# Experts one half of the tokens at a time, with the second attention begun among them, and value products five times a batch

## The diff under test

Products with values are made for three key tiles at a time (0 to 2, 3 to 5, 6 to 8, then 9 and 10, then 11 and 12 inside the next batch), with five buffers of `probs` in place of two; the 32 products for maxima are spread between them, and run 10 ahead. The experts are walked in 16 steps, eight for the first half of the tokens and eight for the second, and each step loads its expert's weights anew. Keys, values, stacked keys, the first half of the queries and the maxima of the second attention's first batch are placed among these steps. The ones are written by GpSimd in place of the DMA, and the bias of the values is added where ScalarE copies the transposed output, in place of a product and eight additions at the start.

```diff
+PBUFS = 5
+EARLY = 10
...
+        def pbuf(b, t):
+            return (13 * b.number + t) % PBUFS
+        def ahead_of_row(b):
+            return EARLY - 1 if 1 <= b.number < B - 1 else 0
+        def slot(b, u):
+            return (UNITS + 1) * (B * b.L + b.number) + u - (u < ahead_of_row(b - 1))
+        def row_slot(b):
+            return (UNITS + 1) * (B * b.L + b.number) + UNITS + ahead_of_row(b)
+        def units_at(b, k):
+            start = b.number == 0
+            units = (2 * k, 2 * k + 1) if start and k < EARLY else (EARLY + k,)
+            pairs = [(b + 1 + u // UNITS, u % UNITS) for u in units]
+            return [(n, u) for n, u in pairs if n.exists()]
...
-            for n in range(2):
-                sp.dma_start(arena[QROWS:SROWS, n * HALF:n * HALF + HALF], a["ones"]).then_inc(d_ones, 16)
...
+            if L == 0:
+                sp.wait_ge(s_xnT, 2 * LN_OF["x0"] + 1)
+                for g, chunks in ((0, range(1)), (1, range(1, NCH))):
+                    for j in chunks:
+                        sp_stack(sp, b0, j)
+                    sp.wait_ge(s_qs, g + 1)
+                    compact(sp, g)
+                for j in range(NCH):
+                    sp_ctx(sp, b0 + 2, j)
+            else:
+                sp.wait_ge(m_dn, 2 * E_)
...
-            nc.tensor.matmul(ps[:, MX, 0:D], b_v[L][:, 0:1].broadcast_to([128, 128]), w_o[L][:, :],
-                             start=True, stop=True).then_inc(s_vbp, 1)
...
+            else:
+                pe.wait_ge(m_y, STEPS)
...
+                    def values(*ts):
+                        for t in ts:
+                            pe_PV(pe, b, t)
...
+                    maxima(0)
+                    scores(0)
+                    if b.off and not first:
+                        pe_onT(pe, b2 - 2)
+                    if b.off and first and L:
+                        pe_q(pe, 1, 1, bank=PREP)
+                    maxima(1)
+                    scores(1)
+                    maxima(2)
+                    keys(0)
+                    maxima(3, 4)
+                    if not (first and b.off == 0):
+                        pe_PV(pe, b - 1, 11)
+                        pe_PV(pe, b - 1, 12)
+                    maxima(5)
+                    scores(2)
+                    maxima(6)
+                    scores(3)
+                    maxima(7)
+                    next_values(0, 0)
+                    maxima(8)
+                    next_values(0, 1)
+                    maxima(9)
+                    scores(4)
+                    maxima(10)
+                    scores(5)
+                    maxima(11)
+                    keys(1)
+                    maxima(12, 13)
+                    values(0, 1, 2)
+                    maxima(14, 15)
+                    next_values(1, 0)
+                    scores(6)
+                    maxima(16)
+                    next_values(1, 1)
+                    maxima(17)
+                    scores(7)
+                    maxima(18)
+                    scores(8)
+                    maxima(19)
+                    keys(2)
+                    maxima(20, 21)
+                    values(3, 4, 5)
+                    maxima(22, 23)
+                    scores(9)
+                    next_values(2, 0)
+                    maxima(24)
+                    next_values(2, 1)
+                    maxima(25)
+                    values(6, 7, 8)
+                    maxima(26)
+                    keys(3)
+                    maxima(27)
+                    scores(10)
+                    maxima(28)
+                    scores(11)
+                    maxima(29)
+                    next_values(3, 0)
+                    maxima(30)
+                    scores(12)
+                    if (b + 1).exists():
+                        pe_mrow(pe, b + 1)
+                        pe.wait_ge(s_V, nth(4, b + 1, 3))
+                    if first and L and b.off == 0:
+                        pe_ln(pe, LN_OF["x1"], 1, bank=PREP)
+                    if not first:
+                        if b.off:
+                            pe_oproj(pe, b2 - 2)
+                        else:
+                            pe_heads_x(pe, b2 - 2)
+                    maxima(31)
+                    values(9, 10)
+                    if last and b.off:
+                        pe.wait_ge(s_x, nth_pair(b2 - 2))
...
-            wait(ac, s_PV, nth(13, b, t - 2))
-            nc.scalar.activation(probs[0:KT[t], buf_of(b, t), :].rearrange("k (a c) -> k a c", a=2),
+            wait(ac, s_PV, nth(13, b, t - PBUFS))
...
-            nc.scalar.activation(o_T[:, :], ps[:, PREP, 0:128], ACT.Copy).then_inc(s_onT, 1)
+            nc.scalar.activation(o_T[:, :], ps[:, PREP, 0:128], ACT.Identity, bias=b_v[b.L][:, 0:1]).then_inc(s_onT, 1)
...
+        KEYS_AT = (1, 4, 7, 9)
+        VALUES_AT = (3, 6, 8, 10)
...
+        def pool_ones(po, L, n):
+            nc.gpsimd.memset(arena[QROWS:SROWS, n * HALF:n * HALF + HALF], ONES_BF).then_inc(s_ones, 1)
+            po.wait_ge(s_ones, 2 * L + n + 1)
...
+            for s in range(STEPS):
+                e, n = s % E_, s % 2
+                if s == 0:
+                    sp.wait_ge(g_arena, 1)
+                wait(sp, m_w, s - 1)
+                sp.dma_start(w_1[n], at(flat1, e * (D * HID), D * HID).rearrange("(c h) -> c h", h=HID)).then_inc(d_w1[n], 16)
+                wait(sp, m_dn, s - 1)
+                sp.dma_start(w_2[n], at(flat2, e * (D * HID), D * HID).rearrange("(h c f) -> h c f", h=128, c=HC)).then_inc(d_exp[n], 16)
+                sp.dma_start(b_1[n][:, :], at(flatb, e * HID, HID).rearrange("(h c) -> h c", c=HC)).then_inc(d_exp[n], 16)
+                if s == 4:
+                    sp.wait_ge(g_b2, 1)
+                    for j in range(NCH):
+                        sp_stack(sp, Bt(1, 0, 0), j)
+                if s == 9:
+                    for j in range(NCH):
+                        sp_ctx(sp, Bt(1, 0, 2), j)
...
+            def up(s):
+                half, n = s // E_, s % 2
+                pe.wait_ge(m_w, s + 1)
+                if s % E_ == 0:
+                    wait(pe, m_h, 4 * (s - 1) + c + 1)
+                    for k, (w, x) in enumerate(((1, 0), (0, 1), (0, 0))):
+                                                x_r[:, x, 512 * half:512 * half + 512], start=(k == 0), stop=(k == 2))
+                    if s >= MAX_FROM:
+                        pe_max(pe, b0, 8 * (s - MAX_FROM) + c, banks=(2, 3))
+            def down(s):
+                n = s % 2
+                pe.wait_ge(m_h, 4 * (s + 1))
+                pe.wait_ge(d_exp[n], 32 * (s // 2) + 32)
+                wait(pe, m_y, s - 1)
+                        last = nc.tensor.matmul(ps[:, n, 128 * t:128 * t + 128], hT[n][:, c, 128 * t:128 * t + 128],
+                    if t == 3:
+                        last.then_inc(m_dn, 1)
+                    if MAX_FROM <= s + 1 < STEPS:
+                        pe_max(pe, b0, 8 * (s + 1 - MAX_FROM) + 4 + t, banks=(2, 3))
+                    if s == STEPS - 1 and t == 1:
+                        pe_mrow(pe, b0)
+            def keys_and_values(s):
+                if s in (2, 3):
+                    pe.wait_ge(m_y, 1)
+                    pe_K(pe, b0, s, s)
+                if s in (4, 5):
+                    pe.wait_ge(s_kf, nth(4, b0, s - 2))
+                    pe_V(pe, b0, s - 4, s - 2)
+                if s == 6:
+                    for j in (2, 3):
+                        pe.wait_ge(s_V, nth(4, b0, j - 2))
+                        pe_V(pe, b0, j, j)
+                if s in (7, 8):
+                    pe.wait_ge(s_V, nth(4, b0, s - 5))
+                    pe_K(pe, b0 + 1, s - 7, s - 5)
+                if s in (9, 10):
+                    pe.wait_ge(s_kf, nth(4, b0 + 1, s - 8))
+                    pe_K(pe, b0 + 1, s - 7, 3)
+            for s in range(STEPS):
+                up(s)
+                if s == 1:
+                    pe.wait_ge(g_sel, 1)
+                    for t in range(TILES):
+                        last = nc.tensor.transpose(ps[0:E_, t // 4, 128 * (t % 4):128 * (t % 4) + 128],
+                                                   g_w[:, t, :], ident)
+                    last.then_inc(g_selTp, 1)
+                    pe.wait_ge(g_selT, 1)
+                    for t in range(TILES):
+                        last = nc.tensor.matmul(ps[:, 2 + t // 4, 128 * (t % 4):128 * (t % 4) + 128],
+                                                selT[:, 128 * t:128 * t + 128], b_2[:, :], start=True, stop=True)
+                    last.then_inc(g_b2, 1)
+                if s == E_ + 1:
+                    pe.wait_ge(s_kf, nth(4, b0 + 1, 0))
+                    pe_ln(pe, LN_OF["x1"], 0, bank=2)
+                if s:
+                    down(s - 1)
+                if s == E_ + 1:
+                    pe_q(pe, 1, 0, bank=2)
+                keys_and_values(s)
+            down(STEPS - 1)
```

(228 more changed lines are left out.)

258 lines of the change are left out of this document (103 added, 155 removed).

## What the kernel has to compute

```python
x = x + xattn0(ctx, ctx, layernorm(x))          # 16 heads, 64 queries, 1601 keys, in each of 16 batches
x = x + linear_attention(layernorm(x))
x = x + moe(layernorm(x))
x = x + xattn1(layernorm(x), ctx, ctx, mask)    # the same sizes as xattn0
x = x + gaussian_attention(layernorm(x))
x = x + bit_ffn(layernorm(x))

# xattn: softmax(q @ k.T / sqrt(8)) @ v, k and v projected from ctx (1601 x 128 for each batch); then @ Wo + bo
# moe: 8 experts, all computed for all 1024 tokens, top 2 kept by their weight:
gate_probs = softmax(x @ Wg + bg)
h = gelu(einsum('bsf,efh->bseh', x, W1) + b1)   # 128 -> 512
expert_out = einsum('bseh,ehf->bsef', h, W2) + b2
return einsum('bsef,bse->bsf', expert_out, selected)
```

## Baseline

| | |
|---|---|
| median of 3 runs | 1226.88 us |
| profiled execution, its time | 1226.19 us |
| profiled execution, its span | 1224.4 us |
| TensorE busy | 1086.8 us (89%) |
| VectorE busy | 840.5 us (69%) |
| ScalarE busy | 816.6 us (67%) |
| GpSimd busy | 612.3 us (50%) |
| mean DMA rate | 97 GB/s |
| share of the chain that ended last: TensorE | 78% |

### Its profile

How to read it: one execution, slowest core, us unless ns; L and a number is a source line. 1 busy time by engine, 2 the same in 40 slices (tenths; PEclk the granted TensorE clock), 3 DMA queues, 4 the chain that set the end, 5 groups by cost and what they waited for, 6 DMA issues and landing times.

```text
span 1224.4 us, 34177 instructions
## 1 busy us (share of the span) xinstructions
PE 1086.8 (89%) x14149; PEld 775.6 (63%) x14150; DVE 840.5 (69%) x1748; ACT 816.6 (67%) x1166; POOL 612.3 (50%) x564
## 2 busy tenths in 40 slices
PE   4599999999999997669997599999999999995644
PEld 2277777777777764349994277777777777764523
DVE  4677777777777766572117677777777777847567
ACT  3288888887888765343443288888788888774645
POOL 3767767776767600131104666777775777401400
PEclk9699999999999998879999699999999999996666
DMA  5864545445445440011114854544454544300000
GB/s 149 169 142 123 133 127 133 122 126 130 130 125 132 105 114 2 2 44 35 35 27 108 160 138 126 133 129 124 121 135 123 138 123 126 83 2 1 1 1 18
DMA packets 143467, 119.27 MB, mean 97 GB/s; under 512 B 47624, under 2 KB 128656, under 8 KB 143248
## 3 DMA queue, kind: packets, MB, share of 16 engines
q1 hardware_dynamic: 143312, 117.08, 38.1%
HBM read 34.66 MB, written 0.52 MB: 29 GB/s over the span
## 4 chain that ended last, share of the span: by engine, by line
PE 78%; DVE 9%; ACT 3%; SPq 3%; DMA 2%; issue 2%; POOL 2%; POOLq 0%; ACTq 0%; DVEq 0%
PE ps L441 18%; PE ps L415 16%; PE ps L429 15%; PE ps L395 7%; PE ps L389 5%; PE ps L1149 5%; PE ps L1137 3%; DMA arena<-k_parts 2%; SPq L292 2%; PE ps L456 1%; PE ps L378 1%; ACT probs L589 1%; PE ps L349 1%; DVE arena L1471 1%; POOL arena L1411 1%
## 5 line engine op out<-in xcount | busy, mean ns | idle before, releaser
L670 DVE TENSOR_REDUCE row_max<-ps 128x1 f32<-128x401 f32 (+1 forms) x1024 | 577.1, 573 | 160.1 <-PE ps L415 138.4
L589 ACT ACTIVATE probs<-ps 128x1024 f32<-128x1024 f32 (+1 forms) x416 | 425.7, 1023 | 91.0 <-PE ps L429 81.0
L415 PE MATMUL ps<-arena,q_max 96*128 96x401 bf16 (+1 forms) x1024 | 349.9, 346 | 19.2 <-DMA arena<-k_parts 14.1
L441 PE MATMUL ps<-probs,v_sb 128*18 128x128 f32 x6656 | 263.0, 276 | 0.7 <-ACT probs L589 0.7
L429 PE MATMUL ps<-q_cur,arena 112*128 112x128 bf16 (+1 forms) x3328 | 256.6, 220 | 0.0
L429 PEld LDWEIGHTS ps<-q_cur,arena 112*128 112x128 bf16 (+1 forms) x3328 | 219.4, 99 | 37.0 <-issue 10.4
L765 POOL TENSOR_TENSOR k_rest<-k_rest,k_parts 128x512 f32<-128x512 f32 (+1 forms) x128 | 122.2, 955 | 167.2 <-ACT k_rest L573 166.2
L441 PEld LDWEIGHTS ps<-probs,v_sb 128*18 128x18 f32 x6656 | 146.5, 97 | 82.2 <-issue 71.3
L415 PEld LDWEIGHTS ps<-arena,q_max 96*128 96x128 bf16 x1024 | 101.9, 100 | 131.1 <-issue 104.8
L603 POOL TENSOR_TENSOR ctx_r<-ctxT,ctx_r 128x512 fp32r<-128x512 f32 x84 | 107.1, 1276 | 136.0 <-ACT ctx_r L597 136.0
L395 PE MATMUL ps<-w_v,ctxT 128*128 128x128 f32 (+1 forms) x832 | 129.3, 276 | 3.4 <-ACT v_sb L582 3.4
(11 more groups left out here) (238 smaller groups left out, 1029.4 us busy)
## 6 DMA issues: line engine op xcount, KB each, us to landing
arena<-k_parts SPq DMA_DIRECT2D x576, 128.0 KB, 2.7
ctxT<-in_ctx SPq DMA_DIRECT2D x96, 256.0 KB, 3.0
arena<-in_w SPq DMA_DIRECT2D x16, 256.0 KB, 2.9
arena<-k_parts SPq DMA_DIRECT2D x192, 16.2 KB, 1.9
q_compact<-q_parts SPq DMA_DIRECT2D x24, 128.0 KB, 2.4
arena<-in_ones SPq DMA_DIRECT2D x4, 400.2 KB, 10.3
ctxT<-in_ctx SPq DMA_DIRECT2D x32, 32.5 KB, 2.2
x_tok<-in_x SPq DMA_DIRECT2D x1, 512.0 KB, 4.3
```

The lines of the kernel that those rows point to most:

```text
L415: nc.tensor.matmul(ps[:, max_bank(u, ahead), 0:n], q_max[b.par][:, p, :, :], k_stack[b.par][0:QROWS, p, c0:c0 + n], start=True, stop=True) ...
L441: last = nc.tensor.matmul(ps[32 * j:32 * j + VW, PVB, 128 * s:128 * s + 128], v_sb[b.par][0:KT[t], t, p, :], probs[0:KT[t], buf_of(b, t), ...
L589: nc.scalar.activation(probs[0:KT[t], buf_of(b, t), :].rearrange("k (a c) -> k a c", a=2), SC[buf_of(b, t)][0:KT[t], :, :], ACT.Exp).then_ ...
L670: nc.vector.tensor_reduce(row_max[:, j, p:p + 1], ps[:, max_bank(u, ahead), 0:MAX_PART[j][1]], axis=AX.X, op=ALU.max).then_inc(s_red, 1)
```

## Timing with the edit

New time over old: 0.9951, so close to no change.

The changed kernel took 1220.92 us (median of 20 runs, 1217.64 to 1227.08) against 1227.33 us of the kernel before (20 runs, 1222.13 to 1232.03). The ratio is 0.9951, with a 95% interval of 0.9936 to 0.9965: 6 us faster, where 48 were forecast. The profiled execution has a span of 1219.2 us.

A forecast was written before the change was run, and what follows sets the result against it. TensorE was taken to set the pace in the two attentions, until ScalarE is near. 1226.9 - 38 (attentions) - 8 (experts to second attention) - 2 (beginning) gave about 1179 us, range 1150 to 1208.

The forecast's parts named there:

- 38 us were forecast: Both attentions: 51 us saved by fewer switches in 32 batches, less 13 us of waits, leaves 38.
- TensorE sets the pace, and switches into and out of value products cost about 0.2 us: Attentions: TensorE busy 374.6 of 376 us; five groups for 13 save eight switches, 1.6 us a batch, 51 us.
- Waits for ScalarE's bursts cost 0.4 us a batch, 13 us: Attentions: ScalarE's exponentials come in bursts between key and value copies in fixed order; charged 0.4 us a batch, 13 us.
- From the experts to the second attention a net gain of 8 us: Experts' end to second attention: 49 us shrink to some 8, less 13, 15 and 5 us given back; net 8.
- The gain was forecast at 41: Last expert's end to second attention's first products: of 49 us, mostly stacking keys by DMA, only some 8 stay.
- The cost was forecast at 33: Given back: about 13 us of products among the experts, some 15 for late weights, about 5 for GpSimd's ones.
- The late weights behind the 24 transfers: Experts: 24 stacking transfers stand in the one queue ahead of step 5's weights; some 15 us given back.
- The 5 us for GpSimd's writing of ones: Experts: GpSimd writes ones before it splits weights; about 5 us given back.
- products and ones: Experts: about 13 us of products now among them and about 5 us for GpSimd's writing of ones.
- The beginning of the kernel, net 2 us: Kernel's start: dropped transfers and additions and GpSimd's writing of ones about cancel; 2 us gain counted.
- each attention would gain in all of its batches: Both attentions: 1.6 us saved and 0.4 us of waits charged in each of 32 batches, leaving 38 us.

## Looking back

### Why the prediction was wrong

The main cause of the measured outcome is a gain paid back. Making the value products in five groups a batch instead of 13 is worth 53 us: with this alone undone the changed kernel took 1272.9 us instead of 1220.9. But the change brought three waits that have nothing to do with the grouping, together worth 30.5 us: expert weights queued behind a block of 24 DMA transfers, a wait of GpSimd for queries that are read much later, and a VectorE copy held up at the start. With the three moved out of the way the kernel took 1189.8 us. The rest of the change, without these waits, cost 17 us net: the new order of the products within a batch and slow first batches, less what the second attention's early beginning gave over what the experts paid. So 6 us were left of 53.

The forecast of 1179 us missed by 42. By the starts of products in the two traces, 34 of these lie in the two attentions, where 38 us were forecast and 4 came; another 8 lie between the experts and the second attention, where 8 were forecast and about 0.4 came.

- **TensorE sets the pace, and switches into and out of value products cost about 0.2 us.** Right. Eight switches fewer were counted at 51 us and are worth 53 (0.22 us each). The distances between starts in eight steady batches agree: value products took 6.32 us a batch instead of 7.24, maxima 5.89 instead of 6.33 and scores 6.09 instead of 6.26, together 1.5 us less. Value products are column tiled (18 columns of weights, four side by side), the products around them are not. The Trainium skill says that TensorE drains at such a change: "Mode switching requires drain" (TensorEngine Tiling (Array Packing), Key Properties). The trace agrees that a group pays once, with 0.57 us for a group of one key tile and 1.44 for one of three, so about 0.43 for each further tile. The change of type alone, f32 beside bf16, does not cost it: four value projections, which are f32 over the full width, take 0.44 us between two maxima, 0.11 each, and 32 products of their form in an unbroken row among the experts take 3.57 us, 0.11 each as well.
- **Waits for ScalarE's bursts cost 0.4 us a batch, 13 us.** The engine was the wrong one, and the size somewhat small. With the grouping undone the new order takes 26.82 us a batch against 26.15 of the old one, 0.67 more; in the changed kernel itself the 1.5 us gained a batch shrink to 1.1. TensorE waited for ScalarE's exponentials for 5.1 us in the whole program, but 9.2 us in 26 places for VectorE's row maxima. The repeated one is a wait of 0.3 us a batch, behind value projections (3.31 us a batch with it, 2.95 before), where VectorE now gathers the maxima in the middle of its reductions and TensorE's next maximum finds no free bank. Why the undone grouping shows 0.67 and not 0.4 was not isolated.
- **From the experts to the second attention a net gain of 8 us.** It was about 0.4: 39.2 us gained at the beginning, 38.7 paid among the experts. The gain was forecast at 41, from 49 us between the experts' last product and the attention's first that shrink to 8. But the 49 were counted from the wrong product: 32 more, to 649.2 us, belong to the last expert, so 45.6 us stood there, and they shrank to 6.1. The cost was forecast at 33. The late weights behind the 24 transfers were put at 15 us of it and are 16 by the run that spreads these transfers over four steps (1205.6 us). The 5 us for GpSimd's writing of ones, however, did not delay a weight: its 5.4 us end at 540.7, the weights behind it are split by 543.3, and the step that needs them starts at 545.0. The underestimated term is what now lies among the experts: 38.7 less 16 leaves 23 us, where 18 had been counted for products and ones. The last four steps, which now hold maxima too, went from 6.3 to 7.8 us each.
- **The beginning of the kernel, net 2 us.** The first scores came 0.9 us earlier, because a new wait ate the rest. VectorE's copy that widens the pair mask took 5.9 us ahead of the first layer norm; placed behind it, it takes 0.7, and the first scores come 6.8 us earlier.
- **The step that failed most: each attention would gain in all of its batches.** The 23 steady batches gained 24.5 us, 1.07 each, near the 1.2 forecast. The first ones lost: the first two of the first attention 3.9 us, the first three of the second 18.3. These five were to give 6 us and cost 22, which is 28 of the 42 us missed. About 10 us are GpSimd's wait for queries that are first read for batch 8: moved later, the kernel took 1210.6 us. In the second batch of the second attention TensorE waits 2.8 us for a row maximum while VectorE, from 728.4 to 731.9 us, splits the second half of the queries, work that stood ahead of this attention before. The likely reason for what remains is that the first batch now has 42 maxima to make instead of 32, while in the first attention VectorE is busy 24.06 of its 30.03 us and the granted clock is 0.84 (0.92 before). These last two were read from the traces only, not tested.

The range of 1150 to 1208 treated the waits of the newly placed work as small corrections to the gain. Of the 30.5 us that three of them cost, the forecast had the 16 for late weights; the other 14 and the slow first batches it had at nothing.

### What to carry to other kernels

Grouping column tiled products was worth what the switches cost (53 us, 51 forecast), and this could be read from the distances between starts of a trace before it was built: entry and exit, times the number of switches saved. Ahead of a change that moves one stage into another, list for each in-order engine and for the DMA queue what stands behind each newly placed instruction; here a block of 24 transfers, a wait placed several batches too early, and one copy cost 30.5 us together, more than half of the gain. Price the first batches of a pipeline apart from the steady ones: they take the work that was moved. A wait belongs where its data is read first, not where it used to be free.

### What the runs showed of the hardware that was not expected

Some VectorE operations wait until a GpSimd write to SBUF is over, others do not. VectorE and GpSimd at the beginning of the changed kernel, and VectorE with the copy placed behind the layer norm:

```profile
5.45 0.81 DVE L1954 CAST ident_bf<-consts 128x128 bf16<-128x128 f32 x1 [5.45 <-DMA x_tok<-in_x]
6.09 0.17 DVE L1955 MEMSET ones<- 128x128 f32 x1
6.31 5.90 DVE L1956 CAST own_wide<-consts 16x1024 bf16<-16x1024 f32 x1
```

```profile
0.74 10.92 POOL L901 MEMSET arena<- 16x6404 f32 x2 [0.29 <-POOLq L2060]
```

```profile
6.24 0.81 DVE L373 BATCH_NORM_STATS2 st<-x_tok 128x6 f32<-128x128 f32 x4
...
9.40 2.92 DVE L383 TENSOR_SCALAR probs<-x_tok,mv,rstd 128x128 f32<-128x128 f32 x4
...
13.58 0.69 DVE L1963 CAST own_wide<-consts 16x1024 bf16<-16x1024 f32 x1
```

GpSimd's two writes of ones take 5.43 us each, and the second lasts until 11.66 us. The copy begins at 6.31, just behind the start of the second write, and ends at 12.21, though it takes 0.69 without it. The first cast, 0.23 us in the kernel before, takes 0.81 and ends as the first write does. With the copy placed behind the layer norm, the layer norm's scaling waits in its place: four operations take 2.92 us instead of 1.12 and end at 12.32. VectorE's statistics do not wait: they run beside the second write and take 0.81 us, as before. The Trainium skill has the rule (SBUF — State Buffer, SBUF: two separate sides): the port pair that the two engines share "is an **exclusive lock**, not a bandwidth split". The trace agrees for the copies and the scaling, which end 0.1 to 0.7 us behind the write; that VectorE blocks GpSimd in the same way, no run here shows.

The same may show once a batch. The operation that makes the low part of the gathered maxima, 8 elements wide, has a median of 172 ns in the kernel before and 1005 ns after, where it now falls beside GpSimd's operations on SBUF; in total 28.1 us instead of 8.8. In one batch of the first attention it ends as GpSimd's operation beside it does, at 208.4 us, and TensorE's wait for a row maximum follows:

```profile
207.25 1.15 POOL L891 TENSOR_TENSOR k_rest<-k_rest,k_parts 128x512 f32<-128x512 f32 x1
207.42 1.01 DVE L800 SCALAR_TENSOR_TENSOR max_parts<-neg_max,max_parts 128x8 bf16<-128x8 f32 x1
```

That it is the shared port here too was not tested.

A further point is the clock. After the 14.7 us wait among the experts the granted clock was 0.50, the lower of the two levels, for the next 5.49 us, so that the wait cost 2.7 us more than its length: the same number of products took 2.74 us in the next step, at 0.99. It was 0.50 again for 4.94 us behind the second attention's 7.9 us wait.
